# Graph attention and feed-forward kernel: block-end merge placed in the edge loop's block; block bases, column sums, expert loads and the last layer-norm groups arranged anew

**Trace summary.** How to read it: one execution, slowest core, us unless ns; L and a number is a source line. 1 busy time by engine, 2 the same in 40 slices (tenths; PEclk the granted TensorE clock), 3 DMA queues, 4 the chain that set the end, 5 groups by cost and what they waited for, 6 DMA issues and landing times. The chain is left out here.

```text
span 2969.6 us, 35673 instructions
## 1 busy us (share of the span) xinstructions
PE 2234.4 (75%) x8662; PEld 1521.2 (51%) x8662; DVE 2268.7 (76%) x3626; ACT 1025.9 (35%) x2822; POOL 1860.1 (63%) x1993
## 2 busy tenths in 40 slices
PE   0947777787787777777877877777777762789997
PEld 0624545454454444444544544444444441778886
DVE  7848898988888998888889889888887883713224
ACT  2713333333333333333333333333333330623332
POOL 2257777777777777777777777777777753371000
PEclk9958788878889888888898888898897885589999
DMA  8466566657666666667666666566666642110000
GB/s 265 175 152 188 172 189 180 178 167 211 190 179 185 190 179 182 177 175 216 177 186 191 181 180 186 167 187 202 186 191 174 191 129 62 53 32 14 21 18 33
DMA packets 240722, 468.64 MB, mean 158 GB/s; under 512 B 57466, under 2 KB 148268, under 8 KB 240288
## 3 DMA queue, kind: packets, MB, share of 16 engines
q0 software_dynamic: 90000, 262.14, 32.0%
q1 hardware_dynamic: 149696, 204.29, 21.9%
q10 hardware_dynamic: 848, 0.26, 0.0%
HBM read 379.04 MB, written 87.41 MB: 157 GB/s over the span
## 5 line engine op out<-in xcount | busy, mean ns | idle before, releaser
L1004 POOL DMA_INDIRECT src_in<-t_node_rows,row_src x1760 | 1684.3, 957 | 572.5 <-issue 501.6
L1066 PE MATMUL p_sum<-weighted,hot 128*128 128x264 f32 x3520 | 1095.1, 465 | 368.7 <-issue 253.3
L1066 PEld LDWEIGHTS p_sum<-weighted,hot 128*128 128x128 f32 x3520 | 770.7, 228 | 679.8 <-issue 367.1
L1220 DVE SCALAR_TENSOR_TENSOR prod<-p_enc,near 128x512 f32<-128x512 f32 x880 | 561.2, 678 | 77.8 <-ACT near L1146 74.7
L1270 DVE TENSOR_TENSOR weighted<-src_in,p_turn 128x1024 f32<-128x1024 f32 x440 | 533.7, 1214 | 97.9 <-PE p_turn L1055 67.9
L1224 DVE TENSOR_REDUCE dots<-prod 128x32 f32<-128x1024 f32 x440 | 536.8, 1220 | 15.2
L1167 ACT COPY sums<-p_sum 128x264 f32<-128x264 f32 x440 | 164.5, 374 | 742.1 <-PE p_sum L1066 737.3
L1146 ACT COPY near<-p_pick 128x272 f32<-128x272 f32 x440 | 169.8, 386 | 553.4 <-PE p_pick L1045 553.4
L1045 PE MATMUL p_pick<-win,hotT 128*128 128x272 f32 x880 | 360.2, 495 | 0.6 <-issue 0.6
L1038 PE MATMUL p_enc<-expander,attrT 30*128 30x256 bf16 x1760 | 307.9, 300 | 5.4 <-DMA attrT<-t_block_attr 5.4
L1038 PEld LDWEIGHTS p_enc<-expander,attrT 30*128 30x128 bf16 x1760 | 174.0, 121 | 117.2 <-issue 75.6
(11 more groups left out here) (350 smaller groups left out, 1651.7 us busy)
## 6 DMA issues: line engine op xcount, KB each, us to landing
win<-t_node_rows SPq DMA_DIRECT2D x440, 136.0 KB, 3.1
t_block_sums<-sums SPq DMA_DIRECT2D x110, 528.0 KB
hotT<-t_block_places SPq DMA_DIRECT2D x110, 256.0 KB, 4.4
src_in<-t_node_rows,row_src POOLq DMA_INDIRECT x1760, 2.8
attrT<-t_block_attr SPq DMA_DIRECT2D x330, 36.0 KB
t_node_rows<-out_rows SPq DMA_DIRECT2D x49, 136.0 KB, 1.7
x<-in_x SPq DMA_DIRECT2D x4, 1536.0 KB, 24.9
out_x<-x SPq DMA_DIRECT2D x48, 128.0 KB
```

The source lines that it names most:

```text
L1004: pool.indirect_dma_start(src[:, q.par, b, k, :], None, scr["rows"], bass.IndirectOffsetOnAxis(ap=row_src[:, group % 2, k, at_block:at_blo ...
L1066: last = nc.tensor.matmul(p_sum[b % 2][:, 0:ROW], hot[:, q.par, b, :], weighted[:, b, k, :], start=(k == 0), stop=(k == W - 1))
L1220: nc.vector.scalar_tensor_tensor(prod[:, 2 * half:2 * half + 2, :], p_enc[(PAIRS * b + half) % len(p_enc)][:, :, :], 0.0, near[:, q.par, b ...
```

**Starting point.**

| what | value |
|---|---|
| time before, median of 3 runs | 2976.41 us (2975.3 to 2976.63) |
| the profiled execution: its own time, its span | 2971.36 us, 2969.6 us |
| busy, share of the span: PE, DVE, ACT, POOL | 75%, 76%, 35%, 63% |
| indirect gathers of the edge loop (L1004) | 1760, mean 957 ns, then 0.30 us of issue each |
| store of the bases (L368): issue, landing | 148.0 us, 10.9 us later; read back from 158.9 |
| store of the first group's attributes (L127): issue, landing | 149.85 us, 13.0 us later |
| first work of the edge loop's block | 163.5 us |
| last gather of the edge loop's rows | issued at 2422.87 us |
| wait for the last store of sums (L957) | 2.3 us |
| gather of the last item tile in the merge (L1486) | landing 3.9 us after issue |
| epilogue's first work | 2496.23 us |
| PEclk of the slice 2524 to 2598 us | 5 (tenths of full speed) |

**Task.**

```python
# x (6250, 256), 200000 edges sorted by dst, edge_attr (200000, 3); H = 8 heads of 32
def _L0_gnn_ref(x, W, a_src, a_dst, edge_W, edge_b, bias, edge_attr, edge_index):
    h = (x @ W.T).reshape(n, H, D)
    h_src = h[src]
    h_dst = h[dst]
    alpha = jnp.einsum('ehd,hd->eh', h_src, a_src) + jnp.einsum('ehd,hd->eh', h_dst, a_dst)
    enc = jax.nn.relu(edge_attr @ edge_W.T + edge_b).reshape(-1, H, D)
    alpha = alpha + jnp.sum(enc * h_dst, axis=-1)
    alpha = jnp.where(alpha >= 0, alpha, 0.2 * alpha)
    amax = jax.ops.segment_max(alpha, dst, num_segments=n)
    ex = jnp.exp(alpha - amax[dst])
    denom = jax.ops.segment_sum(ex, dst, num_segments=n)
    attn = ex / jnp.maximum(denom[dst], 1e-10)
    out = jax.ops.segment_sum(h_src * attn[..., None], dst, num_segments=n)
    return out.reshape(n, H * D) + bias

def _L0_ffn_ref(x, Wr, br, W1, b1, W2, b2, gamma, beta):
    logits = jnp.mean(x, axis=1) @ Wr + br
    ...                                   # softmax, capacity scale, softmax; 2 of 8 experts, the same for all rows
    h = jax.nn.gelu(jnp.einsum('nd,edf->enf', xf, W1) + b1[:, None, :], approximate=False)
    y = jnp.einsum('enf,efd->end', h, W2) + b2[:, None, :]
    out = jnp.einsum('ne,end->nd', w_dense, y).reshape(B, S, D)
    return _layer_norm(out + x, gamma, beta)

x = x + _L0_gnn_ref(_layernorm(x, axis=-1), ..., edge_index)
x = x + _L0_ffn_ref(_layernorm(x, axis=-1)[None], ...)[0]
```

**Modification.**

`merge_blocks` is gone as a block of its own. Its instructions go to the end of each engine's stream in the edge loop's block, on tiles whose use is over. `prepare_merge` is cut into four parts that VectorE runs after the steps 6, 5, 4 and 3 from the end. The counts per node (`place_gains`, `count_blocks`) stand between the last two steps. The maxima are loaded as contiguous rows, once the last are kept, ahead of the last two stores, and are put in order by a copy on VectorE. The bases are turned from a column into a row by TensorE and copied from PSUM, instead of stored and loaded. The column sums are one product with a column of ones as weights, for 256 columns, instead of two products with the tile as weights, for one column each; the mean row is then turned. The first half of the expert loads (W1, b1) of both experts goes ahead of the second (W2, b2), each with a semaphore of its own. The last group of the final layer norm is cut in 6 and 3 tiles.

```diff
@@ prologue
-            sp.wait_ge(s["base_made"], 1)
-            sp.dma_start(scr["bases"].rearrange("(g p) -> p g", p=P), base_int[:, :], ...).then_inc(s["base_stored"], 16)
...
-            sp.dma_start(keep["base_i"][:, :], scr["bases"][0:BLOCKS].rearrange("(o n) -> o n", o=1)).then_inc(s["base_loaded"], 16)
...
+            pe.wait_ge(s["based"], 1)
+            for g in range(GROUPS):
+                last = nc.tensor.transpose(p_w[0:1, g * P:(g + 1) * P], base[:, g:g + 1], keep["ident"][:, :])
+            last.then_inc(s["base_up"], 1)
...
+            nc.vector.tensor_copy(keep["base_i"][:, :], p_w[0:1, 0:BLOCKS]).then_inc(s["base_moved"], 1)
@@ edge_loop, SyncE
             def last():
-                for k in (STEPS - 2, STEPS - 1, STEPS):
-                    store(straight(k - 1))
+                store(straight(STEPS - 3))
+                sp.wait_ge(s["tops_kept"], STEPS)
+                for q in range(Q):
+                    sp.dma_start(top_of[:, q, :, :].rearrange("h n e -> h (n e)"),
+                                 keep["tops"][q * H:(q + 1) * H, :, :].rearrange("h n e -> h (n e)")).then_inc(s["tops_in"], 16)
+                for k in (STEPS - 2, STEPS - 1):
+                    store(straight(k))
@@ edge_loop, GpSimd
+                for one in s_stored:
+                    pool.wait_ge(one, 16 * STEPS // RING)
+                t = ITILES - 1
+                pool.indirect_dma_start(item_parts[0:last_n, t, :], None, scr["sums"], ...).then_inc(parts_in, 16)
+                pool.wait_ge(parts_in, 16 * ITILES)
+                pool.wait_ge(s["merge"], MERGE_READY)
+                for t in range(ITILES):
+                    n = item_rows(t)
+                    pool.wait_ge(s["whole"], t + 1)
+                    pool.indirect_dma_start(scr["sums"], ..., whole[0:n, t, :], None).then_inc(s["put"], 16)
@@ edge_loop, TensorE
             def last():
                 body(straight(STEPS - 2), 1)
+                count_blocks()
                 body(straight(STEPS - 1), 0)
                 for b in range(2, Q):
                     add_up(straight(STEPS - 1), b)
+                merge_items()
@@ edge_loop, VectorE
             def last():
                 body(straight(STEPS - 2))
-                prepare_merge()
+                place_gains()
                 body(straight(STEPS - 1), False)
                 for b in range(2, Q):
                     weigh(straight(STEPS - 1), b)
+                chain_tops()
+                scale_parts()
...
                 body(straight(k))
+                if k == STEPS - 6:
+                    merge_flags_first()
+                if k == STEPS - 5:
+                    merge_flags()
+                if k == STEPS - 4:
+                    merge_flags_done()
+                    merge_together()
+                if k == STEPS - 3:
+                    merge_targets()
+            def chain_tops():
+                in_order = top_of.rearrange("h q n e -> h n q e")
...
+                nc.vector.tensor_copy(by_step(chain_tops_of), in_order).then_inc(s["twice"], 1)
...
@@ epilogue
-    lasts = [(t0, t0 + 8 if t0 + 9 < TILES else TILES) for t0 in range(0, TILES - 1, 8)]
+    lasts = [*((t0, t0 + 8) for t0 in range(0, TILES - 9, 8)), (TILES - 9, TILES - 3), (TILES - 3, TILES)]
...
+            for k in range(TOPK):
+                sp.dma_start(w1[:, k, :, :], ...).then_inc(s["expert_up"], 16)
+                sp.dma_start(b1[:, k, :], ...).then_inc(s["expert_up"], 16)
+            for k in range(TOPK):
+                sp.dma_start(w2[:, k, :, :], ...).then_inc(s["expert_down"], 16)
+                sp.dma_start(b2[:, k, :], ...).then_inc(s["expert_down"], 16)
...
-                for i in range(2):
-                    last = nc.tensor.matmul(p_up[i][:, 0:1], moe[0:rows, t, i * P:(i + 1) * P], ones[0:rows, :], ...)
+                last = nc.tensor.matmul(p_up[0][0:1, 0:D], ones[0:rows, :], moe[0:rows, t, :], ...)
...
-            pe.wait_ge(s["expert"], 64 * TOPK)
+            pe.wait_ge(s["expert_up"], 32 * TOPK)
...
+            nc.vector.tensor_scalar(mean_row[:, :], p_up[0][0:1, 0:D], 1.0 / N, None, ALU.mult).then_inc(s["mean_row"], 1)
+            dve.wait_ge(s["mean_up"], 1)
+            nc.vector.tensor_copy(mean[:, :], p_up[1][:, 0:2]).then_inc(s["mean"], 1)
...
+            t0, t1 = lasts[whole]
+            for t in range(t0, t1, 2):
+                for u in range(2):
+                    gather_down(t + u, u)
+                finish([t - 8, t - 7])
+            finish([t1 - 8, t1 - 7])
+            merge_group(whole)
+            invert(whole)
+            for n, t in enumerate(range(t1, TILES)):
+                finish([t0 + 2 * n, t0 + 2 * n + 1])
+                gather_down(t, t % 2)
+            merge_group(whole + 1)
+            invert(whole + 1)
+            finish([TILES - 3, TILES - 2])
             finish([TILES - 1])
```

More of the change, by code:

```diff
@@ L854, in edge_loop, with over_parts, over_rows @@
         row_of = lambda v: v.rearrange("p (q h) -> p q h", q=Q)
+        freed, free_at = parts[:, :, :].rearrange("p f s -> p (f s)").bitcast(F32), [0]
+        rows_freed, rows_at = src[:, 0, :, :, :].rearrange("p q k n -> p (q k n)"), [0]
+        def over_parts(rows, n):
+            free_at[0] += n
+            assert free_at[0] <= KA * SLOTS // 2
+            return freed[0:rows, free_at[0] - n:free_at[0]]
+        def over_rows(rows, n):
+            rows_at[0] += n
+            assert rows_at[0] <= Q * W * TABROW
+            return rows_freed[0:rows, rows_at[0] - n:rows_at[0]]
+        top_of = over_parts(H, ITEMS).rearrange("h (q n e) -> h q n e", q=Q, e=2)
+        chain_run = over_parts(H, ITEMS)
+        gains = over_parts(P, GROUPS)
+        in_tile = over_parts(P, GROUPS * NT).rearrange("p (g t) -> p g t", g=GROUPS)
+        past = over_parts(NT, P)
+        in_row = turned[:, :].bitcast(F32).rearrange("p (g q) -> p g q", g=GROUPS)
+        sum_row = moved[:, :].bitcast(F32)[0:NT, 0:P]
+        chain_tops_of, scale = over_rows(H, ITEMS), over_rows(H, ITEMS)
+        scales = over_rows(P, ITILES * H).rearrange("p (t h) -> p t h", h=H)
+        whole = over_rows(P, ITILES * ROW).rearrange("p (t n) -> p t n", n=ROW)
+        over = over_rows(ITILES - 1, ROW)
+        item_parts, together, parts_in = keep["parts"], keep["together"], keep["pool_dma"]["parts"]
+        p_scales = p_enc[0][:, 0, 0:ITILES * H].rearrange("p (t h) -> p t h", h=H)
+        p_over = p_enc[1][0:ITILES - 1, :, :].rearrange("p j n -> p (j n)")[:, 0:ROW]
+        p_chain = [one[:, :, :].rearrange("p j n -> p (j n)")[:, 0:ROW] for one in p_enc[2:4]]
+        p_gain, p_past, p_at = p_pick[:, 0:GROUPS], p_pick[0:NT, P:2 * P + 1], p_pick[:, 3 * P:3 * P + NT]
+        last_n = ITEMS - (ITILES - 1) * P
+        item_rows = lambda t: P if t < ITILES - 1 else last_n
+        blocks_in = lambda g: min(P, BLOCKS - g * P)
         s_attr = [m.sem(f"s_attr_loaded{i}") for i in range(RING)]
@@ L862, in edge_loop @@
         names = """waited_by_pe waited_by_pool ones_set zeros_set apart hot far hotT picked near enc prod dots raw full score row_top rowT run tops back below
-            weight own_weight weighted merge summed sums tops_kept biased moved rows_out rows_up rows_turned attr_made table_stored item items_made items_stored""".split()
+            weight own_weight weighted merge summed sums tops_kept biased moved rows_out rows_up rows_turned attr_made table_stored item items_made items_stored
+            tops_in gains_up gains hots past_up past carry at_made at_up sum_at twice chain_run chain_tops
+            fall scale scaled_up scales made chained whole last_up over put""".split()
         s = {n: m.sem("l_" + n) for n in names}
@@ L1099, in body, with count_blocks @@
                 add_up(q, 1)
+            def count_blocks():
+                pe.wait_ge(s["merge"], MERGE_READY)
+                pe.wait_ge(s["near"], Q * STEPS)
+                for g in range(GROUPS):
+                    up = nc.tensor.transpose(p_gain[:, g:g + 1], keep["gain"][0:1, g * P:(g + 1) * P], keep["ident"][0:1, 0:1])
+                up.then_inc(s["gains_up"], 1)
+                pe.wait_ge(s["hots"], GROUPS)
+                for g in range(GROUPS):
+                    n = blocks_in(g)
+                    up = nc.tensor.matmul(p_past[:, 0:P], in_tile[0:n, g, :], in_row[0:n, g, :], start=(g == 0), stop=(g == GROUPS - 1))
+                up.then_inc(s["past_up"], 1)
@@ new lines, in merge_items @@
+            def merge_items():
+                pe.wait_ge(s["scale"], 1)
+                for t in range(ITILES):
+                    n = item_rows(t)
+                    nc.tensor.transpose(p_scales[0:n, t, :], scale[:, t * P:t * P + n], keep["ident"][0:H, 0:H]).then_inc(s["scaled_up"], 1)
+                for t in range(ITILES - 1):
+                    pe.wait_ge(s["made"], t + 1)
+                    up = nc.tensor.matmul(p_over, keep["at_end"][:, t, :], item_parts[:, t, :], start=(t == 0), stop=(t == ITILES - 2))
```

(95 more changed lines are left out.)

189 lines of the change are left out of this document (39 added, 150 removed).

**Outcome.** Run time went down by 1.1%.

The changed kernel takes 2941.86 us (median of 4 runs, 2936.91 to 2944.69) against 2975.86 us for the kernel before on the same chip: a ratio of 0.9887, 95% interval 0.9874 to 0.9899, 34 us less. Repeated in a later set of runs it took 2941.14 us, ratio 0.9885 (0.9869 to 0.9902).

The account below looks back on a forecast made before the run. GpSimd's gathers (1.25 us each) set the edge loop's unchanged pace; the change acts at stage seams, where engines wait in series. Terms 17 + 3 + 1 + 5 - 1 + 2.5 + 5 = 32.5 us, so 2944 us; range 2932 to 2957 us.

Parts of the forecast that it names:

- The merge term, 17 us: Last sums copy to item scaling: maxima load under the last step, last store and item gather remain; 17 us less.
- The prologue term, 1 us: Prologue: the bases' round trip ended near 162.3, the attribute store landed near 162.8, so only about 1 us goes.
- The preparation's move, 3 us: Before the last step: TensorE idled 8.17 us, mostly behind prepare_merge; place_gains costs some 5 us there; 3 us less.
- four earlier steps take it: Edge loop's end: four earlier steps take prepare_merge, behind which TensorE mostly idled 8.17 us before the last step.
- The column sums, 5 us: Epilogue column sums: more streaming should raise TensorE's clock; of about 27 tiles in a row, 5 us gained.
- the prediction's other case: Clock stays halved (6 us lost), merge pieces delay gathers, new code stalls over 25 us: 2982 us; slower 0.02.
- ScalarE and VectorE set the pace behind the rise: Column sums: once more streaming raises the clock, ScalarE and VectorE set the pace; 5 us gained.
- The experts' loads, 2.5 us: Experts: TensorE waited for a b1 load queued behind the first expert's W2 and b2; asked first, 2.5 us earlier.
- 1 us for the mean: Epilogue, after the column sums: turning the mean gives back 1 us.
- The tail, 5 us: After the last deviation: three tiles take 3.5 us, nine about 10; six finishes squeeze in before the gather; 5 us less.

**Why the prediction was right.**

**The main cause.** The kernel is 34 us faster (2975.86 to 2941.86 us) because its seams, the places where one stage hands over to the next, are shorter, and above all the one between the edge loop and the merge: from the copy of the last sums to the first put of merged rows 13.7 us pass instead of 30.0, 16.4 us less. In the kernel before, the start of the merge's block (6.74 us behind the last copy), the load of the maxima (8.95 us) and the scans with their turns (8.00 us) stood in series; now the load runs under the last step, and the scans end ahead of the last gather's landing. This is read from the two timelines: no run put the merge back into its own block. The form of the load alone (rows in place of 8-byte pieces), tried in the kernel before, was worth 3.9 us of that stretch.

**The merge term, 17 us, was right.** It was worked out as the last store's landing plus a gather of 3.9 us, then scaling. The scaling starts 6.95 us behind the last copy instead of 23.69, 16.7 us less, and what it waits for is that gather.

**The barrier behind the merge was missed.** The prediction had no term for the seam between merge and epilogue. GpSimd drains its queue at the end of a block. Before, the drain behind the 1,760 gathers of the loop ran out under the loop's last blocks, and the merge's short block had one of 0.70 us. In one block it begins only when the merge is through: 8.38 us with nothing else left to do, and the stretch from the last put to the first gather of the epilogue grew from 4.1 to 11.8 us. A drain put where GpSimd waits anyway brought the last one back to 0.70 us and the kernel to 2931.94 us, beside 2941.14 us for the changed kernel on the same chip. This loss of 7.7 us was made up by gains that the prediction had sized too small.

**The prologue term, 1 us, was sized too small.** The prediction saw that the round trip of the bases ended just ahead of the attribute store's landing, and took the store's 13.0 us for its own cost. It was the queue's: the bases' 512 pieces of 4 bytes held up what was issued behind them. Without them the store lands in 5.9 us and the loop starts 5.2 us earlier. With the store of the bases alone put back, unread, the attributes took 12.3 us and the kernel 2947.59 us. The Trainium skill, "DMA: Bandwidth & Descriptors", Specifications, has transfers below 512 bytes under line rate; this case agrees, with 10.1 us for 2 KB in pieces of 4 bytes.

**The preparation's move, 3 us, is not resolved.** It did shorten the gap between the last two steps, by 3.3 us against the kernel before and by 4.9 us against the changed kernel with the preparation put back. But that kernel took 2941.28 us, the same as the changed one, and the four gaps between row maxima ahead of the last took 79.0 to 83.2 us in the profiles with the parts spread against 78.6 to 80.5 us in those without. The step "four earlier steps take it" counted nothing for what the parts cost there; they seem to have cost some 2 us, within the spread of these gaps.

**The column sums, 5 us, were right, and the clock did rise.** The stretch went from 34.2 to 28.7 us. The granted clock is 0.50 (1.2 GHz) over the whole stretch with the old sums and 1.00 (2.4 GHz) from about 2552 us with the new ones; a tile's sum takes 0.94 us at the low level and 0.52 us at the high one, against 0.65 us for the old four records. So at half clock the new form is the slower, as the prediction's other case had it. With the old sums put back alone the clock stayed at 0.50 and the stretch took 5.6 us longer. With the old sums and each tile turned three times the clock rose too, and the old records fell to 0.34 us, though weight loads filled TensorE's time as before. That speaks for the streamed columns, as the prediction had it, but the rise came only after 36 us of such turns, so what brings it is not settled. The Trainium skill, "TensorE: Matmul & The Clock Gate", Part 1, describes a gate that goes by how busy the array has been; the traces show such a gate's two levels, 0.50 and 1.00, but busy time as the profile counts it does not tell them apart: 5.00 of 5.00 us occur at either. The prediction let ScalarE and VectorE set the pace behind the rise. In the 5 us from 2565 us VectorE did nothing (0.00 us) while TensorE was busy for 5.00 us and ScalarE for 4.92 us, so it was not VectorE; which of the other two it was is not separated.

**The experts' loads, 2.5 us, less 1 us for the mean.** The stretch from the mean to the first product is 2.4 us shorter in all, the turned mean row (some 0.7 us) included, so the load's own part was somewhat larger than forecast. The load that ended the wait in the kernel before (issued at 2604.88 us, 5.88 us to landing) was not b1, as the prediction read it, but the second expert's b2: all eight loads shared one semaphore. So part of the gain is that b2 is no longer waited for. Put back in the old order, the first product came 5 us later; the kernel's median rose by 2 to 3 us and its ratio to the kernel before not at all (0.9883 against 0.9887), so the size at the end is not settled.

**The tail, 5 us, was sized too small.** The prediction feared that six tiles' finishes would delay the gather of the last product. It starts at 2929.70 us, when that product ends, so they fit; 5.7 us of VectorE are left behind it instead of 12.8, 7.1 us less. With one group of nine put back the 12.8 us were there again.

**In sum**, forecast and measured in the two profiles: merge and preparation 20 and about 17 (19.5 with the puts' 2.3 us; the puts take 8.7 or 10.3 to 10.6 us in the profiles of the changed kernel and its variants, so this part is chance), prologue 1 and 5, barrier nothing and 8 lost, sums 5 and 5.5, loads less mean 1.5 and 2.4, tail 5 and 7. That the total came so close is in part luck: two errors of some 8 us each cancel, the missed drain on one side, prologue, tail, loads and sums on the other.

**What to carry to other kernels.**

When blocks are fused, look at what each engine's drain at the block's end was hidden under before: put a drain of the engine that issues indirect transfers where it waits anyway. Take tiny-element stores out of a queue ahead of the stores that a barrier waits for; their cost shows as the landing time of others. Where TensorE is busy but at the low clock, a form that streams more columns can be the faster one, and only the clock in the stretch's rows tells.

**What the runs showed of the hardware that was not expected.**

- GpSimd's drain took 8.38 us behind 1,767 gathers and 7 puts although all had been waited for, 5.7 us behind 70 (from the last gather's end), and 0.70 us behind 8 transfers. It is not in proportion to their number, and by what it goes stayed open.
- A store of 2 KB in 4-byte pieces landed in 10.1 us, and a store issued 1.9 us behind it landed in 12.3 us instead of 5.9.
- TensorE can be busy without a break and stay at the low clock: with the one-column sums put back it was busy for 33.00 of 33.00 us (2546 to 2579 us) at a granted clock of 0.50.
- The same untouched part of the loop took 2131.0 to 2142.2 us in thirteen profiles, so a term of 2 or 3 us can be read from its stage but not from a median of four runs.

The fastest version run is the changed kernel with the early drain: 2931.94 and 2933.86 us in two sets, 0.9861 and 0.9855 of the kernel before.
